# Clearing on ScalarE, early expert loads and a new final sum in a layer norm, attention and mixture-of-experts kernel

### What does this kernel compute?

```python
xn = layernorm(x)                                  # x: 4 x 1024 tokens of 128, f32
q, k, v = (xn @ W.T).reshape(b, s, 16, 8)          # for Wq, Wk, Wv
scores = einsum('bshd,bstd->bsht', q, k) / sqrt(8) # 16 x 16 heads, within a token
attn = (softmax(scores) @ v).reshape(b, s, 128) @ Wfc.T
g = softmax(xn @ Wg + bg)                          # 8 experts
top2 = top_k(g, 2); p = softmax(top2 scores)
ffn = sum over the top 2 of p * (relu(xn @ W1[e] + b1[e]) @ W2[e] + b2[e])   # hidden size 512
out = x + attn + ffn
```

### What does the change do?

- Head: ScalarE clears `qk[:, 1]` and `vb[:, 0]` with copies of zeros ahead of its first other copy; GpSimd clears `vb[:, 1]` once all chunks are normalised.
- Attention: a small exponential of the gate goes ahead of the value loads of chunk 1, and each chunk's eight value loads are split around an exponential.
- Experts: SyncE loads the weights of the first four tiles ahead of the wait for the scatters, and the first two slot tiles ahead of the metadata (weights and row numbers of all slots). VectorE takes the first hidden tile ahead of the slot weights.
- Tokens: a partition now holds 32 neighbouring tokens, so x is loaded and the output stored in longer pieces; a token's two expert rows are neighbours in `ybuf`.
- End: SyncE loads `ybuf` in 8 sets of 512 KB by plain DMAs into the place of `vb`, VectorE adds both rows of each token to `xt`, and SyncE stores each set.

```diff
-SETS = NC // 2
+SETS = NC
+SET = NT // SETS
+        y_of = vb[:].rearrange("p b n d x -> p (b n d x)")[:, 0:TOP * NT * DM].rearrange("p (t k c) -> p t k c", k=TOP, c=DM)
-        x_v = x.rearrange("(t p) c -> p t c", p=P)
-        out_v = out.rearrange("(t p) c -> p t c", p=P)
+        x_v = x.rearrange("(p t) c -> p t c", p=P)
+        out_v = out.rearrange("(p t) c -> p t c", p=P)
+        ybuf_v = ybuf[0:NY].rearrange("(p t k) c -> p t k c", p=P, k=TOP)
...
+            def load_slots(u):
+                r, (at, n) = u % RING, blocks(u)
+                at_least(sp, xg_tr, u - RING + 1)
+                sp.dma_start(xg[:, r, 0:n], slots_v[:, at:at + n, 0:DM]).then_inc(xg_in[r], 16)
+
+            def load_weights(u):
+                r, (at, n) = u % RING, blocks(u)
+                e = sp.value_load(eid_i[0:1, at:at + 1], min_val=0, max_val=E - 1)
+                at_least(sp, y_sum, u - RING + 1)
+                sp.dma_start(wb[:, r, :], wpack[bass.ds(e, 1), :, :].rearrange("a p n -> (a p) n")).then_inc(wb_in[r], 16)
+
+            sp.wait_ge(eid_ready, 1)
+            sp.wait_ge(slot_ready, 1)
+            for u in range(RING):
+                load_weights(u)
             write_outputs(NC - 2)
             gather_outputs(NC - 2)
-            sp.wait_ge(eid_ready, 1)
             sp.wait_ge(routed, 16 * TOP * NT)
+            load_slots(0)
+            load_slots(1)
             sp.dma_start(metas[:], slots_v[:, :, DM:ROW]).then_inc(metas_in, 16)
-            for u in range(RING):
-                load_tile(u)
+            load_slots(2)
+            load_slots(3)
             write_outputs(NC - 1)
             gather_outputs(NC - 1)
             for u in range(RING, NU):
-                load_tile(u)
-
+                load_slots(u)
+                load_weights(u)
+
+            for u in range(NU - RING, NU):
+                sp.wait_ge(y_out[u % RING], 16 * (blocks_out(u) + blocks(u)[1]))
             for n in range(SETS):
-                sp.wait_ge(y_added[n], 16 * TOP)
-                sp.dma_start(out_v[:, 2 * n * TB:2 * (n + 1) * TB, :], xt[:, 2 * n * TB:2 * (n + 1) * TB, :]).then_inc(stored, 16)
+                sp.dma_start(y_of[:, SET * n:SET * (n + 1)], ybuf_v[:, SET * n:SET * (n + 1)]).then_inc(y_in[n], 16)
+            for n in range(SETS):
+                sp.wait_ge(y_added, n + 1)
+                sp.dma_start(out_v[:, SET * n:SET * (n + 1), :], xt[:, SET * n:SET * (n + 1), :]).then_inc(stored, 16)
...
# GpSimd
             rstds(0)
-            g.memset(qk[:, 1], 0.0).then_inc(qk_zero, 1)
             rstds(1)
-            g.memset(vb[:, 0], 0.0).then_inc(vb_zero, 1)
             rstds(2)
+            rstds(3)
+            pool.wait_ge(xn_ready, NC)
             g.memset(vb[:, 1], 0.0).then_inc(vb_zero, 1)
-            rstds(3)
...
-            pool.wait_ge(fc_added, NC)
-            for k in range(TOP):
-                for n in range(SETS):
-                    if k > 0:
-                        pool.wait_ge(y_added[n], 16 * k)
-                    tiles_, rows = slice(2 * n * TB, 2 * (n + 1) * TB), slice(k * N + 2 * n * CH, k * N + 2 * (n + 1) * CH)
-                    pool.dma_start(xt[:, tiles_, :], ybuf[rows].rearrange("(t p) c -> p t c", p=P), accum_op=ALU.add).then_inc(y_added[n], 16)
...
# ScalarE
+            act.wait_ge(fill_ready, 1)
+            for to, cleared in ((qk[:, 1].rearrange("p k h g -> p (k h g)"), qk_zero), (vb[:, 0].rearrange("p b d x -> p (b d x)"), vb_zero)):
+                for at in range(0, to.shape[1], 1024):
+                    n = min(1024, to.shape[1] - at)
+                    last = nc.scalar.copy(to[:, at:at + n], zeros[:, 0:n])
+                last.then_inc(cleared, 1)
 
             transposed_tokens(0)
...
             exps(0, 1)
-            load_values(1)
             act.wait_ge(gexp_in, 3)
             nc.scalar.activation(gm[:, 4, :], gm[:, 3, :], ACT.Exp).then_inc(gexp, 1)
+            load_values(1, range(0, 4))
             for k in range(1, NC):
                 later = k + AHEAD
                 exps(k, 0)
+                load_values(k, range(4, REGIONS))
...
                 if k + 1 < NC:
-                    load_values(k + 1)
+                    load_values(k + 1, range(0, 4))
...
# VectorE
+            hidden(0)
             slot_weights()
             dve.wait_ge(dst_ready, 1)
-            hidden(0)
             add_attention(NC - 2)
...
             outputs(NU - 1)
+            for n in range(SETS):
+                tiles_ = slice(SET * n, SET * (n + 1))
+                dve.wait_ge(y_in[n], 16)
+                v.tensor_tensor(xt[:, tiles_], xt[:, tiles_], y_of[:, tiles_, 0], ALU.add).then_inc(y_half, 1)
+                dve.wait_ge(y_half, n + 1)
+                v.tensor_tensor(xt[:, tiles_], xt[:, tiles_], y_of[:, tiles_, 1], ALU.add).then_inc(y_added, 1)
```

More of the change, by code:

```diff
@@ L220, in build @@
         y_out = sems("y_out", RING)
-        y_added = sems("y_added", SETS)
+        y_in = sems("y_in", SETS)
+        y_half = sem("y_half")
+        y_added = sem("y_added")
         stored = sem("stored")
@@ L310, in _ @@
                     write_head(later, 2)
-            write_outputs(NC - 2)
-            gather_outputs(NC - 2)
-            def load_tile(u):
+            def load_slots(u):
[3 more added lines that the diff above has]
+            def load_weights(u):
                 r, (at, n) = u % RING, blocks(u)
                 e = sp.value_load(eid_i[0:1, at:at + 1], min_val=0, max_val=E - 1)
-                at_least(sp, xg_tr, u - RING + 1)
-                sp.dma_start(xg[:, r, 0:n], slots_v[:, at:at + n, 0:DM]).then_inc(xg_in[r], 16)
                 at_least(sp, y_sum, u - RING + 1)
@@ L322, in _ @@
             sp.wait_ge(eid_ready, 1)
+            sp.wait_ge(slot_ready, 1)
+            for u in range(RING):
+                load_weights(u)
+            write_outputs(NC - 2)
+            gather_outputs(NC - 2)
             sp.wait_ge(routed, 16 * TOP * NT)
+            load_slots(0)
+            load_slots(1)
             sp.dma_start(metas[:], slots_v[:, :, DM:ROW]).then_inc(metas_in, 16)
-            for u in range(RING):
-                load_tile(u)
+            load_slots(2)
+            load_slots(3)
             write_outputs(NC - 1)
@@ L466, in _ @@
                             pattern=[[1, P]], channel_multiplier=-1).then_inc(const, 1)
-            g.iota(xrow[:, :, ROW - 1], [[P, NT]], base=0, channel_multiplier=1, **exact).then_inc(const, 1)
+            g.iota(xrow[:, :, ROW - 1], [[TOP, NT]], base=0, channel_multiplier=TOP * NT, **exact).then_inc(const, 1)
             g.iota(eidx[:], [[1, E]], base=0, channel_multiplier=0, **exact).then_inc(const, 1)
@@ L488, in _ @@
                                             in_=ys[:, u % RING, n, :], in_offset=None).then_inc(y_out[u % RING], 16)
-            for u in range(NU - RING, NU):
-                pool.wait_ge(y_out[u % RING], 16 * (blocks_out(u) + blocks(u)[1]))
-            pool.wait_ge(fc_added, NC)
-            for k in range(TOP):
-                for n in range(SETS):
-                    if k > 0:
-                        pool.wait_ge(y_added[n], 16 * k)
-                    tiles_, rows = slice(2 * n * TB, 2 * (n + 1) * TB), slice(k * N + 2 * n * CH, k * N + 2 * (n + 1) * CH)
-                    pool.dma_start(xt[:, tiles_, :], ybuf[rows].rearrange("(t p) c -> p t c", p=P), accum_op=ALU.add).then_inc(y_added[n], 16)
         @block.scalar
@@ L526, in stage_heads, with load_values @@
                     stage_head(m, k)
-            def load_values(m):
+            def load_values(m, some=range(REGIONS)):
                 b = m % 2
@@ L532, in load_values @@
                 v_v = qkv[m, 2].rearrange("(b t d x) -> b t d x", b=REGIONS, t=H, d=HD)
-                for n in range(REGIONS):
+                for n in some:
                     row = 32 * (n % 4) + 16 * (n // 4)
@@ L815, in slot_weights @@
                 v.scalar_tensor_tensor(weight, signed, -1.0, signed, ALU.mult, ALU.max).then_inc(meta, 1)
-                v.tensor_scalar(second, signed, 0.0, float(N), ALU.is_lt, ALU.mult).then_inc(meta, 1)
+                v.tensor_scalar(second, signed, 0.0, 1.0, ALU.is_lt, ALU.mult).then_inc(meta, 1)
                 v.scalar_tensor_tensor(empty, signed, 0.0, empty_row[:], ALU.is_equal, ALU.mult).then_inc(meta, 1)
```

### What does the profiler show before the change?

One profiled execution on the slowest core, in us unless ns is written; L12 is line 12 of the kernel. 1 busy time (PEld: TensorE's weight loads), 2 busy tenths in 40 slices (PEclk: granted clock), 3 DMA queues, 4 the chain that ended last, 5 costly groups with the idle time before them and its releaser, 6 DMA issues.

```text
span 351.3 us, 10168 instructions
## 1 busy us (share of the span) xinstructions
PE 263.6 (75%) x4245; PEld 223.5 (64%) x4245; DVE 158.4 (45%) x402; ACT 75.8 (22%) x173; POOL 184.3 (52%) x210
## 2 busy tenths in 40 slices
PE   0399886998998988740599999999999999920000
PEld 0356724776777867730499999999999999920000
DVE  3997453463548745520345445444454454520000
ACT  1135222221300101000123233243243243200000
POOL 6887052457777777771025455446446446358400
PEclk9999655999985869965599999999999999975555
DMA  6997798569786465419967688788788778219998
GB/s 200 384 313 142 158 160 175 85 163 231 170 237 181 137 173 148 122 56 53 297 191 239 220 247 256 246 240 266 231 251 266 240 242 273 98 37 123 179 189 225
DMA packets 103326, 68.89 MB, mean 196 GB/s; under 512 B 64512, under 2 KB 90624, under 8 KB 103280
## 3 DMA queue, kind: packets, MB, share of 16 engines
q1 hardware_dynamic: 87728, 52.52, 56.6%
q0 software_dynamic: 12640, 13.35, 17.2%
q10 hardware_dynamic: 2912, 2.37, 2.8%
HBM read 43.61 MB, written 24.61 MB: 194 GB/s over the span
## 4 chain that ended last, share of the span: by engine, by line
PE 51%; POOL 19%; issue 9%; DMA 7%; DVE 4%; ACTq 2%; SPq 2%; ACT 1%; POOLq 0%
PE ps L995 19%; PE ps L1004 18%; POOL slots L380 17%; PE ps L870 6%; DMA xt<-ybuf 3%; ACTq L535 2%; PE ps L985 2%; PE ps L859 2%; PE ps L885 2%; DMA wb<-in_wpack 1%; DVE xrow L638 1%; DMA xt<-in_x 1%; SPq L318 1%; PE ps L902 1%; PE ps L853 1%
## 5 line engine op out<-in xcount | busy, mean ns | idle before, releaser
L487 POOL DMA_INDIRECT ybuf<-ys,dst_of x71 | 68.0, 957 | 86.7 <-DVE ys L831 72.6
L380 POOL DMA_INDIRECT slots<-xrow,slot x64 | 62.2, 972 | 22.5 <-issue 22.5
L995 PE MATMUL ps<-xgT,wb 128*128 128x256 f32 (+1 forms) x320 | 70.8, 366 | 1.1 <-DMA wb<-in_wpack 1.1
L1004 PE MATMUL ps<-wb,xrow 128*128 128x128 f32 x568 | 69.8, 275 | 0.0
L1004 PEld LDWEIGHTS ps<-wb,xrow 128*128 128x128 f32 x568 | 66.6, 192 | 0.7
L995 PEld LDWEIGHTS ps<-xgT,wb 128*128 128x128 f32 x320 | 54.6, 194 | 7.7 <-DMA wb<-in_wpack 1.5
L593 ACT ACTIVATE xrow<-ps,wb 128x256 f32<-128x256 f32 (+1 forms) x80 | 31.6, 446 | 82.8 <-PE ps L995 82.8
L803 DVE TENSOR_SCALAR xrow<-ps,wb 128x256 f32<-128x256 f32 (+1 forms) x80 | 32.6, 450 | 33.0 <-PE ps L995 33.0
L885 PE MATMUL ps<-qk 32*32 32x64 f32 x2048 | 41.1, 289 | 4.3 <-issue 4.1
L885 PEld LDWEIGHTS ps<-qk 32*32 32x32 f32 x2048 | 33.6, 138 | 15.0 <-issue 13.2
L902 PE MATMUL ps<-vb,etz 128*32 128x72 f32 x1024 | 35.6, 303 | 8.2 <-issue 5.0
(11 more groups left out here) (131 smaller groups left out, 191.2 us busy)
## 6 DMA issues: line engine op xcount, KB each, us to landing
wb<-in_wpack SPq DMA_DIRECT2D x40, 578.0 KB, 4.6
qkv<-stage SPq DMA_DIRECT2D x24, 256.0 KB, 4.5
slots<-xg SPq DMA_DIRECT2D x1, 4795.0 KB, 19.0
qk<-qkv SPq DMA_DIRECT2D x32, 128.0 KB
xt<-ybuf POOLq DMA_DIRECT2D x8, 512.0 KB, 11.7
xg<-slots SPq DMA_DIRECT2D x31, 128.0 KB, 4.7
xt<-in_x SPq DMA_DIRECT2D x4, 512.0 KB, 7.4
vb<-qkv ACTq DMA_DIRECT2D x64, 32.0 KB
```

What stands on the lines that cost most here:

```text
L380: pool.indirect_dma_start(out=slots, out_offset=bass.IndirectOffsetOnAxis(ap=slot[:, k, t:t + 1], axis=0), in_=xrow[:, t, :], in_offset=No ...
L487: pool.indirect_dma_start(out=ybuf, out_offset=bass.IndirectOffsetOnAxis(ap=dst_of[:, at + n:at + n + 1], axis=0), in_=ys[:, u % RING, n, ...
L995: mm(p_h[j][:, 0:n], wb[:, r, w1_at + j * P:w1_at + (j + 1) * P], xgT[:, r, 0:n], start=True, stop=True).then_inc(h_mm, 1)
L1004: last = mm(p_y[u % 2][:, n * DM:(n + 1) * DM], hT[:, r, j, n * P:(n + 1) * P], wb[:, r, w2_at + j * DM:w2_at + (j + 1) * DM], start=(j == ...
```

### How fast was the old version?

| | |
|---|---|
| median of 3 runs | 352.78 us (351.75 to 354.31) |
| profiled execution, own time | 353.16 us |
| its span in the profile | 351.3 us |
| TensorE (PE) busy | 263.6 us, 75% |
| GpSimd (POOL) busy | 184.3 us, 52% |
| VectorE (DVE) busy | 158.4 us, 45% |
| ScalarE (ACT) busy | 75.8 us, 22% |
| the 64 scatters to `slots`, mean of one | 972 ns |
| loads `xt<-ybuf`, issue to landing | 11.7 us (8 of 512 KB) |
| stores `out_y<-xt`, issue to landing | 8.5 us (4 of 512 KB) |
| loads `xt<-in_x`, issue to landing | 7.4 us (4 of 512 KB) |
| mean DMA traffic | 196 GB/s |

### What was expected?

Three stretches on the path that sets the end were to shrink, with TensorE bounding the experts at its own pace: head 4, middle 4.5 and end 14 sum to 22.5 us off, giving 331 us, range 325 to 339.

### Faster or slower?

The edit saved 8.2% of the run time.

The changed kernel takes 324.4 us (323.58 to 324.77) against 353.11 us before, in runs on the same chip: 0.9185 of the time (95% interval 0.9145 to 0.9225), 28.7 us less. The profiled executions span 321.9 and 351.3 us, 29.4 apart. The profiled execution of the changed kernel is the fastest of its four, 0.8 us under their median.

A forecast was written before the change was run, and what follows sets the result against it.

The forecast's parts named there:

- end: From the last scatter's landing: plain loads and stores replace 36 us of accumulating loads and stores with 22 us, 14 less.
- middle: Scatters' landing to first hidden matmul: starts some 5.5 us earlier, later metadata take one back, 4.5 us gained.
- head: Work ahead of the first scatter: 4 us gained, 1.5 at the first chunk and 2.5 by the third exponential's earlier start.
- the term of 22 us from the last landing to the end: Final sum: 4.2 MB loads and 2.1 MB stores at 330 GB/s take 19 us, plus 3 us latency and last additions.
- late metadata would take one back: Expert stage: later metadata hold VectorE between tiles 0 and 1, costing one of the 5.5 us gained.
- the clears: First chunk: without memsets VectorE runs about 2.5 us earlier, but ScalarE clears for about 8.5 us; 1.5 us counted.
- ScalarE's order: Attention: split value loads and the earlier small exponential let the first scatter start another 2.5 us sooner.
- memsets on GpSimd slow VectorE: Head: GpSimd's memsets hold VectorE up; four normalisations took 3.66 us beside a memset, 1.10 without.
- The way named to a slower kernel: Expert stage: TensorE's high clock lost for some 45 us gives about 354 us; slower by over 1% had chance 0.01.

### Why the prediction had the mechanisms right and the time too long

The forecast was 331 us (end 14 us off, middle 4.5, head 4) with a range of 325 to 339; the kernel takes 324.4, just below the range. Faster was right, and each of the three stretches named gave time. Each of the three terms was too small: the end by 3.2 us, the head by 1.9, the middle by about 1.3. The errors point the same way, so they added up.

**The main cause.** Most of the gain comes from the final sum no longer being added in its loads. Of 29.4 us of span, 17.2 come from the end: from the issue of the last expert scatter to the end it took 38.3 us with accumulating loads in 512-byte pieces, and 21.15 with plain loads and VectorE's additions. With accumulating loads put back but the pieces left long, the same stretch took 32.8 us and the whole kernel 334.98 us (the stretch is read from the slowest of four executions, 336.86 us). With plain loads and short pieces (1 KB and 512 bytes) it took 23.3 us and the whole 326.47. Plain loads issued from GpSimd's queue, as the accumulating ones were, kept nearly all the gain (21.85 us, 326.36 in all), so the queue isn't the cause. The adding in the loads thus costs 11 us at long pieces (32.8 less 21.85) and 15 at short ones (38.3 less 23.3, the queue's 0.7 within it). In both pairs the runs also differ in the order of the expert rows and in having 4 sets or 8, which no run tells apart; that the rates of the loads differ as they do makes the adding the cause: about 180 GB/s accumulating at 512 bytes and 204 at 4 KB, with all DMA engines full, against about 347 plain in short pieces and 405 to 448 plain in long ones once they run.

The Trainium skill, "DMA: Bandwidth & Descriptors", section "SWDGE vs HWDGE vs iDMA", says that a DMA that accumulates can only be issued from GpSimd. The Trainium skill, "DMA: Bandwidth & Descriptors", section "Issuing engine by pattern", calls the path of SyncE and ScalarE generally faster. By this case's trace it hardly is, for plain loads of 512 KB: 6.8 us to landing from GpSimd, 6.7 from SyncE.

**The end, mis-sized.** The step that failed is the term of 22 us from the last landing to the end: 19 us for 6.3 MB at 330 GB/s, a rate taken from the traffic around the input loads, plus 3 us of latency and last additions. It gave 14 us of gain; the kernel gained 17.2. Measured are about 19 us in all, from the first load's issue at 303.08 to 321.9. The 6.29 MB themselves moved from about 304.0 to 321.0, 17 us at 370 GB/s, 2 us less than forecast, and ahead of and behind them there were 1.9 us instead of 3. Over the whole stretch, waits included, the mean is 331 GB/s: 330 GB/s thus fits the stretch with its latency in it, and the forecast counted the latency once more. The additions are a limit too: VectorE's sixteen, 0.69 us each, ran nearly without a gap from 306.86 to 317.72, and between the last loads and the later stores, about 312.5 to 315, the traffic fell to between 207 and 379 GB/s.

**The middle, mis-sized.** The forecast was that weights loaded during the scatters, and slots asked for ahead of the metadata, would bring the first hidden matmul 5.5 us nearer to the scatters' end, and that late metadata would take one back. It came 7.1 us nearer (13.0 us behind the last scatter's issue before, 5.9 after). About 1.1 us went back by the third tile (13.5 to 12.4), for the reason given: VectorE got the metadata at 163.42 and reached the next hidden tile only at 166.70. With the old order of these loads and of VectorE's first steps put back, the kernel took 330.54 us, 6.1 more; the forecast was 4.5. What was mis-sized is the way from the scatters' landing to that matmul: 5.3 us by the forecast (160.6 to 165.9), but about 3.6 in the trace, where the first slot load was issued at 154.30, TensorE transposed its tile at 156.63, 2.3 us later, and the matmul followed at 157.85.

**The head, mis-sized.** It was to give 4 us, 1.5 by the clears and 2.5 by ScalarE's order; the first scatter came 5.9 us earlier. The clears put back alone delayed it by 2.5 us (326.44 in all), the value loads put back alone by 3.5 (327.01): together about the 5.9, though the mark varies by 0.7 between executions with the same head (71.98 to 72.67), so each may be that much smaller. The clears were sized by 0.58 us for a copy of 512 elements, 8.5 us in all (sixteen such copies would make 9.3). The nine copies, of up to 1,024 elements, took 7.9 us (3.46 and 4.40) and ended at 13.29. That was early enough not to hold up the gate's first matmuls much: they stand behind the transposes of VectorE's second four tiles, which started at 12.91 instead of 15.42, and started at 13.91, 2.4 us earlier than at 16.33. The value loads cost twice: in the run with them back, GpSimd's slot sums ended 1.7 us later, and VectorE, which waited for an exponential, took them up another 1.8 us late.

That memsets on GpSimd slow VectorE was right: beside a memset of 3.07 us four normalisations took 3.66 us, alone 1.10, and in the run with the clears back 3.28 again. The Trainium skill, "SBUF — State Buffer", section "SBUF: two separate sides", says that the two engines share a pair of ports as an exclusive lock for the length of an instruction, and that an instruction of VectorE in one of its two-port modes is blocked in full by one of GpSimd that started first. The trace agrees: before the change the memset ran from 9.54 to 12.61 us; of the four normalisations issued behind it the first two took 3.09 and 2.90 us and ended within 0.15 us of its end, the other two took 0.33 each. Whether they run in such a mode, no run here shows.

The way named to a slower kernel, half the clock in the experts, didn't occur: from 168 to 298 us the granted clock was 1.00, as from 180 to 310 before.

The four runs that put back one part each account for the gain: 10.6 us for the accumulation, 6.1 for the expert loads, 2.6 and 2.0 for the two parts of the head, 21.3 in all. The kernel before ran up to 1.3 us faster beside these runs than beside the changed kernel; by the ratios to it they come to 11.8, 7.4, 2.9 and 3.3, 25.4 of 28.7. The short pieces add 5.5 by the difference of stretches (38.3 less 32.8) where the loads accumulate, but only 2.1 where they are plain. The parts so make 27 to 31 of 28.7, and no closer account is to be had from these runs.

### What carries over to other kernels?

Where a final sum stands alone at the end, give it plain loads and let an idle engine add; accumulating loads save instructions but moved half as many bytes per microsecond here. Loads that don't depend on a barrier go ahead of it in the queue, and of those behind it, the one the next engine needs first goes ahead of those in tiny pieces. When several terms of a forecast are bounded from cautious rates, their errors don't cancel, and the range has to be widened on that side.

### What did the runs show of the hardware?

- A long accumulating load keeps the 16 DMA engines full (queue 0 at 105% of them in the window) at 204 GB/s; pieces of 4 KB instead of 512 bytes gave it only about 13% (180 to 204).
- The metadata load, 319.5 KB in pieces of 36 bytes, took 8.2 us from issue (155.22) to VectorE's start on it (163.42), and the issues right behind it were long: 5.29 us for one slot load with the old order put back, 6.07 for two in the changed kernel. In the changed kernel VectorE's wait for it is what held the third tile back.
- In the run with accumulating loads in long pieces, whose program is the same up to the experts, the first hidden tile ran at the high clock (granted 1.00), 1.97 us, instead of at half (0.50), 3.75 us: TensorE had then stood idle for 0.6 us, against 3.7 in the changed kernel. The third tile still started 1.6 us later than there (169.31 and 167.71). The last scatter was issued only 0.3 us later (152.24 and 151.96), but the first slot load behind it 1.5 us later (155.81 and 154.30), and with it the metadata (165.02 and 163.42 at VectorE).
